# The first three attended blocks copied at other places of ScalarE's order, and the kernel's end dealt by token half with stores on two queues

## The edit

On ScalarE the attended copies of steps 0, 1 and 2 are taken out of the start of steps 0, 1 and 2 and put into the steps before them (-1, 0, 1); VectorE's matching subtractions move to the ends of those steps. In step -1 the values' copy and the probabilities' copy come ahead of `headT`. SyncE issues the load of weight chunk 10 ahead of a bounce read. At the end VectorE takes all four chunks of token half 0 and two of half 1, GpSimd two of half 1 (before: two of half 0), and TensorE begins the transposes of half 0 after VectorE's four. The stores of tiles 1, 3 and 5, which GpSimd adds, are issued by ScalarE, the other five by SyncE.

```diff
-        LAST_DOWN = (0, 1, 2, 3)
+        LAST_DOWN = ((0, 1, 2, 3), (0, 3, 1, 2))
...
 # SyncE, step(j)
+                if j == 0:
+                    group_chunk(10)
                 if 0 <= j + LEAD - 1 < STEPS:
                     bounce_read(j + LEAD - 1)
-                if j == 0:
-                    group_chunk(10)
...
             for t in range(T):
-                by_pool = sum(k <= t for k in OUT_POOL)
-                if t in OUT_POOL:
-                    sp.wait_ge(s_po, by_pool)
-                else:
-                    sp.wait_ge(s_add, DONE + t + 1 - by_pool)
-                sp.dma_start(out[t], resid[:, t, :]).then_inc(s_out, 16)
+                if t not in OUT_POOL:
+                    sp.wait_ge(s_add, DONE + t + 1 - sum(k <= t for k in OUT_POOL))
+                    sp.dma_start(out[t], resid[:, t, :]).then_inc(s_out, 16)
...
 # GpSimd
-            for e, (h, c) in enumerate(((0, 0), (0, 3))):
+            for e, (h, c) in enumerate(((1, 0), (1, 3))):
                 last_added(e, h, c)
...
 # ScalarE
+            def step_attended(j):
+                act.wait_ge(s_e, j + 1)
+                if j >= 1:
+                    act.wait_ge(s_f, j)
+                act.activation(aoT_hi[:], bank[6][:], ACT.Copy).then_inc(s_ah, 1)
+
+            def step_values_hi(i):
+                if i >= 1:
+                    act.wait_ge(s_e, i)
+                act.activation(vcur_hi[:], value_tile(i), ACT.Copy).then_inc(s_vh, 1)
+
+            def step_probs_hi(i):
+                act.wait_ge(s_br, 16 * (i + PLAG + 1))
+                if i >= 1:
+                    act.wait_ge(s_e, i)
+                act.activation(by_head(probT_hi[:]), landed(i + PLAG, 1), ACT.Copy).then_inc(s_pt, 1)
+
             def step(j, p):
...
-                if valid(j):
-                    ... # attended copy of j
+                if valid(j) and j > 2:
+                    step_attended(j)
...
                     done.then_inc(s_sq, 1)
+                if j in (-1, 0):
+                    step_values_hi(j + 2)
+                if j == -1:
+                    step_attended(0)
                 for n in EARLY_CHUNKS.get(j, ()) if p is None else ():
                     weight_hi(n, None)
                 for m in VALUES_AT.get(j, ()) if p is None else ():
                     copy_values(m)
+                if j == -1:
+                    step_probs_hi(1)
                 if p is not None or 0 <= j < STEPS - 10:
                     weight_hi(10 + j, p)
+                if j in (0, 1):
+                    step_attended(j + 1)
                 if valid(j + LEAD - 1):
                     ... # headT of j + LEAD - 1
-                if valid(j + 2):
-                    ... # values of j + 2
-                if valid(j + 2):
-                    ... # probabilities of j + 2
+                if valid(j + 2) and j not in (-1, 0):
+                    step_values_hi(j + 2)
+                if valid(j + 2) and j != -1:
+                    step_probs_hi(j + 2)
...
-            for e, (h, c) in enumerate(((0, 0), (0, 3))):
-                act.wait_ge(s_it, item(LAST, 13) + KT * h + LAST_DOWN.index(c) + 1)
+            for e, (h, c) in enumerate(((1, 0), (1, 3))):
+                act.wait_ge(s_it, item(LAST, 13) + KT * h + LAST_DOWN[h].index(c) + 1)
...
+            for e, t in enumerate(OUT_POOL):
+                act.wait_ge(s_po, e + 1)
+                act.dma_start(out[t], resid[:, t, :]).then_inc(s_out, 16)
...
 # VectorE
             for j in range(-LEAD, WARM):
                 step(j, None)
+                if j in (-1, 0, 1):
+                    step_attended_lo(j + 1)
...
-            for h, c in ((0, 1), (0, 2), (1, 0), (1, 1), (1, 2), (1, 3)):
-                dve.wait_ge(s_it, item(LAST, 13) + KT * h + LAST_DOWN.index(c) + 1)
+            for h, c in ((0, 0), (0, 1), (0, 2), (0, 3), (1, 1), (1, 2)):
+                dve.wait_ge(s_it, item(LAST, 13) + KT * h + LAST_DOWN[h].index(c) + 1)
...
 # TensorE
-                for c in LAST_DOWN:
+                for c in LAST_DOWN[h]:
...
-                    pe.wait_ge(s_tv, by_vector(LAST, 8) + 1 + (2, 6)[h])
-                    pe.wait_ge(s_pa, LAST)
-                    pe.wait_ge(s_pb, LAST)
+                    pe.wait_ge(s_tv, by_vector(LAST, 8) + 1 + (4, 6)[h])
+                    if h == 1:
+                        pe.wait_ge(s_pa, LAST)
+                        pe.wait_ge(s_pb, LAST)
```

More of the change, by code:

```diff
@@ L1401, in add_out, with step_attended_lo @@
                 dve.tensor_tensor(resid[:, j % T, :], bank[7][:], resid[:, j % T, :], ALU.add).then_inc(s_add, 1)
+            def step_attended_lo(j):
+                dve.wait_ge(s_ah, j + 1)
+                dve.tensor_tensor(aoT_lo[:], bank[6][:], as32(aoT_hi[:]), ALU.subtract).then_inc(s_al, 1)
             def early_lo(n):
@@ L1417, in step @@
                     add_out(j - 1, p)
-                if valid(j):
-                    dve.wait_ge(s_ah, at(p, j) + 1)
-                    dve.tensor_tensor(aoT_lo[:], bank[6][:], as32(aoT_hi[:]), ALU.subtract).then_inc(s_al, 1)
+                if valid(j) and j > 2:
+                    step_attended_lo(j)
                 if valid(j + 3):
```

## What the kernel has to compute

```python
def _L1_xattn_ref(...):
    q = (hidden_states @ q_proj_w.T).reshape(B, Q, 32, 128).transpose(0, 2, 1, 3)
    ...
    q = rmsnorm(q, q_norm_w)
    ...
    scores = jnp.einsum('bhqd,bhkd->bhqk', q, k) * scale + attention_mask
    attn = jax.nn.softmax(scores.astype(jnp.float32), axis=-1)
    out = jnp.einsum('bhqk,bhkd->bhqd', attn, v)
    return out.transpose(0, 2, 1, 3).reshape(B, Q, 32 * 128) @ o_proj_w.T

def _L1_ffn_ref(...):
    gate = jax.nn.silu(jnp.dot(x, gate_proj))
    up = jnp.dot(x, up_proj)
    return jnp.dot(gate * up, down_proj)

x = x + _L1_xattn_ref(_layernorm(x, axis=-1), ctx_4096, mask, ...)
x = x + _L1_ffn_ref(_layernorm(x, axis=-1), ...)
```

## Where the time went without the edit

| | |
|---|---|
| median of 3 runs | 837.85 us |
| profiled execution, its own time | 838.27 us |
| its span | 836.5 us |
| TensorE busy | 819.1 us, 98% of the span |
| VectorE, ScalarE, GpSimd busy | 68%, 64%, 66% |
| chain that ended last | PE 91%, DVE 3%, POOL 2%, ACT 2% |
| GpSimd subtraction `probT_lo` (L798), mean of one | 1291 ns |
| ScalarE exponentials (L1026), mean of one quarter | 362 ns |

### Profiler output for the unedited kernel

How to read it: one execution, slowest core, us unless ns; L and a number is a source line. 1 busy time by engine, 2 the same in 40 slices (tenths; PEclk the granted TensorE clock), 3 DMA queues, 4 the chain that set the end, 5 groups by cost and what they waited for, 6 DMA issues and landing times.

```text
span 836.5 us, 13343 instructions
## 1 busy us (share of the span) xinstructions
PE 819.1 (98%) x3952; PEld 676.3 (81%) x3952; DVE 565.4 (68%) x993; ACT 536.3 (64%) x1773; POOL 551.3 (66%) x555
## 2 busy tenths in 40 slices
PE   9999999999899999999999999999999999999995
PEld 7887888888788888888888888888887777777774
DVE  6516755433566666666666666666568899999996
ACT  4633652245677777777777777777677467677763
POOL 3432642322587777777777777777676268999996
PEclk9999999999999999999999999999999999999999
DMA  9412667105666666666667766666754023444302
GB/s 321 152 39 59 158 170 195 50 1 154 181 183 192 185 188 187 188 187 186 187 190 227 226 190 188 187 185 196 231 158 142 1 82 145 152 151 152 133 19 101
DMA packets 96199, 130.02 MB, mean 155 GB/s; under 512 B 25792, under 2 KB 68672, under 8 KB 96128
## 3 DMA queue, kind: packets, MB, share of 16 engines
q1 hardware_dynamic: 96128, 129.18, 51.5%
HBM read 90.08 MB, written 39.06 MB: 154 GB/s over the span
## 4 chain that ended last, share of the span: by engine, by line
PE 91%; DVE 3%; POOL 2%; ACT 2%; DMA 1%; issue 1%; SPq 0%; POOLq 0%; ACTq 0%; DVEq 0%
PE pair L1667 21%; PE pair L1669 21%; PE pair L1668 21%; PE pair L1835 9%; PE pair L1836 8%; PE pair L1929 6%; PE pair L1689 1%; PE pair L1731 1%; PE pair L1782 1%; PE pair L1759 1%; DVE kv L1267 1%; DMA land<-block_bounce 0%; DMA kv<-in_ctxT_dram 0%; DVE kv L1588 0%; DVE resid L1467 0%
## 5 line engine op out<-in xcount | busy, mean ns | idle before, releaser
L1667 PE MATMUL pair<-split,xnT_hi 128*128 128x512 f32 x288 | 112.5, 391 | 0.3 <-issue 0.3
L1669 PE MATMUL pair<-split,xnT_lo 128*128 128x512 f32 x288 | 112.1, 389 | 0.0
L1668 PE MATMUL pair<-split,xnT_hi 128*128 128x512 f32 x288 | 112.1, 389 | 0.0
L1005 ACT ACTIVATE headT<-land,wqk 128x512 f32<-128x512 f32 x62 | 44.9, 724 | 93.5 <-DMA land<-block_bounce 76.7
L1667 PE MATMUL pair<-split,aoT_hi 128*128 128x512 f32 x244 | 96.4, 395 | 0.5 <-DVE resid L1467 0.5
L1669 PE MATMUL pair<-split,aoT_lo 128*128 128x512 f32 x244 | 95.7, 392 | 0.0
L1668 PE MATMUL pair<-split,aoT_hi 128*128 128x512 f32 x244 | 95.4, 391 | 0.0
L1026 ACT ACTIVATE prob<-pair,nmax 128x128 f32<-128x128 f32 x244 | 85.9, 362 | 12.3 <-DVE nmax L1445 12.1
L1835 PE MATMUL pair<-xnT_hi,split 128*128 128x512 f32 x224 | 90.7, 405 | 2.0 <-DVE kv L1588 1.2
L774 POOL TENSOR_TENSOR prob<-prob,rinv 128x512 f32<-128x512 f32 x61 | 63.6, 1043 | 39.7 <-DVE rinv L1415 39.7
L1836 PE MATMUL pair<-xnT_lo,split 128*128 128x512 f32 x224 | 87.6, 391 | 0.0
(11 more groups left out here) (202 smaller groups left out, 2165.8 us busy)
## 6 DMA issues: line engine op xcount, KB each, us to landing
block_bounce<-tb SPq DMA_DIRECT2D x244, 128.0 KB, 2.3
land<-block_bounce SPq DMA_DIRECT2D x61, 512.0 KB, 3.4
raw<-in_wqo_dram SPq DMA_DIRECT2D x62, 256.0 KB, 3.0
kv<-in_ffn_w_dram SPq DMA_DIRECT2D x14, 768.0 KB, 4.4
kv<-in_ffn_z_dram SPq DMA_DIRECT2D x14, 768.0 KB, 5.7
kv<-key_bounce SPq DMA_DIRECT2D x32, 128.0 KB, 2.9
key_bounce<-tb SPq DMA_DIRECT2D x44, 64.0 KB, 2.1
resid<-in_x_dram SPq DMA_DIRECT2D x2, 1024.0 KB, 8.2
```

The costliest lines, as they stand in the source:

```text
L1667: pe.matmul(dst, l_hi, r_hi, start=first, stop=False)
L1668: pe.matmul(dst, l_hi, r_lo, start=False, stop=False)
L1669: return pe.matmul(dst, l_lo, r_hi, start=False, stop=last)
```

## Timing with the edit

About level: a run takes 0.48% less time than it did.

| | before | after |
|---|---|---|
| median | 838.57 us (10 runs) | 834.10 us (10 runs) |
| ratio to before, 95% interval | | 0.9952 (0.9943 to 0.9960) |
| span of the profiled execution | 836.5 us | 832.3 us |
| TensorE busy | 819.1 us | 818.4 us |
| wait ahead of the second attended block | 2.25 us | none that the profile lists |

The kernel is faster by 4.0 us by the ratio (3.4 to 4.8) and by 4.5 us by the medians. Of the spans' 4.16 us, 0.38 us stood there before the change acts (the first attended block starts at 217.61 us instead of 217.99).

A forecast was written before the change was run, and what follows sets the result against it. TensorE was taken to bound the attention, busy 98% of the span, and the DMA rate the final stores. Start 3.1 us plus end 1.6 us gave 4.7 us, 837.85 to 833.2 us, range 831.9 to 835.4.

The forecast's parts named there:

- The begin: Attention stage's start: removing TensorE's wait saves 1.65 us and keeping its clock high 1.5 us more, 3.1 us in all.
- the end: Kernel's last transposes and stores: eight stores end about 0.8 + 0.8 = 1.6 us earlier.
- a clock that still falls: TensorE after the second attended block's wait: if its clock still falls, the kernel takes 834.7 us instead of 833.2.
- The wait: TensorE ahead of the second attended block: it starts near 223.9 us instead of 225.56, saving 1.65 us.
- The clock: TensorE after that wait: remaining idle of about 0.65 us is short, so the clock stays high, 1.5 us more.
- The copies of steps 1 and 2: ScalarE: these copies wait for output products ahead of headT, but about 2 us remain before the next scores; no cost.
- The strongest way to the other side: Steps 5 and 6: headT behind attended copies delays the bounce, TensorE stalls and drops its clock, about 839 us; slower 0.03.
- the first tile: Kernel's end: transposes of half 0 start near 825.5 us, but VectorE is busy until 826.7; tile added 0.8 us earlier.
- the hole between stores: After the first store, SyncE waited over half a microsecond for GpSimd's tile; two queues close it, about 0.8 us.

## Afterwards

### Why the prediction was right in its sum and wrong in one term

**The outcome and its main cause.** A gain of 4.7 us was forecast, from 837.85 to 833.2 us; measured were 4.0 us by the ratio (0.9952, 0.9943 to 0.9960), 834.10 us against 838.57. It has two causes of nearly equal size. The attended copies that ScalarE takes earlier remove TensorE's 2.25 us wait at the begin of the attention stage, and in the trace 2.03 us of this part's gain last through the attention and 1.88 to the last down part; with only the edits of the begin the kernel took 836.61 us against 838.45 (ratio 0.9979). The dealing of the end by token half lets the transposes and so the stores begin earlier, and the kernel's end takes 14.01 us instead of 15.91; with only the edits of the end it took 837.18 us against 838.45 (ratio 0.9981).

**How far the sum was luck.** The begin was forecast at 3.1 us and gave about 2; the end was forecast at 1.6 us and gave 1.9. The two errors partly cancel. The measured 834.10 us also lies between the forecast 833.2 and the 834.7 that was named for a clock that still falls: the time alone would not have told the two apart, and only the trace shows that the clock stayed up.

**The wait.** It was said that the second attended block would start 1.65 us earlier, bound by headT and the scores behind the same landing. It started 1.95 us earlier against the first block (5.62 us instead of 7.57), with 0.43 us of new idle time ahead of the scores where 0.65 was estimated. The mechanism held but for the last link: the scores and the block overlapped, 0.91 us from start to start instead of 1.16, and what was ready last was GpSimd's low part of the probabilities, at 223.17 us, 0.06 us ahead of the block.

**The clock: the term that failed.** It was said that a short idle time leaves TensorE at full clock and that this is worth 1.5 us more, 3.1 us for the begin in all. The first half is shown: the granted clock in 226 to 230 us rose from 0.57 (3.4 us of it at the 1.2 GHz level) to 1.00, and with nine unused matmuls inside the unchanged wait it was 1.00 too, so it was the idleness that lowered it. The Trainium skill, "TensorE: Matmul & The Clock Gate", section "What's actually happening", says that the gate goes by how busy TensorE has been and knows two levels; the trace agrees, with 0.39 us matmuls at one and 0.63 us at the other. The second half is wrong as a sum. At the start of step 1 TensorE was 3.5 us ahead, 1.95 us by the wait and 1.57 by the clock, so both came in their size; but 1.5 us of them were given back in the next steps, and 2.03 us were left from the sixth attended block on. The forecast put this loss at nothing. The kernel before with only the wait filled, which has that clock gain and no other, was no faster than the kernel before by its runs (0.9993, 0.9984 to 1.0003). It has little slack behind the wait (an estimate from its trace lets at most 0.8 us through), and in the changed kernel a lower clock would also have delayed the second copy and headT, which follow the output product of step 0, by some 0.8 us (an estimate from its trace). So what the clock alone is worth in the changed kernel is not shown; shown is that the two together gave 2 us and not 3.1.

**Where the 1.5 us went.** The other engines of the first steps are tied to a loop of exponentials, block transposes, a write and a read through DRAM, and headT. That loop did not move up with TensorE: its read went out 6.39 us after the first attended block, in the kernel before 6.31. The third attended block waited for the low probabilities, whose read landed at 228.3 us (about 0.6 us lost). The next output product waited for VectorE's addition, and the product of step 2 for the low part of weight chunk 11 (about 0.5 us in all); the chunk had landed at 231.12 us, but GpSimd took it up at 233.49, behind its work for the same loop. The fifth block waited for the attended copy of step 3 (0.3 us). The forecast checked the slack of the next scores alone, not of every input of the next blocks.

**The load of weight chunk 10.** The forecast gave it no term. In the kernel before ScalarE waited 2.85 us for this chunk with headT behind it, so headT started at 229.19 us though its own read had landed at 227.99. With the load ahead of the read the wait is 0.39 us, and headT starts at 228.31 us, at its landing. The third block's low probabilities hang on this, so part of the begin's gain is likely the load's. Every kernel with early copies also has this edit; no run takes it alone, and the share stays open.

**The copies of steps 1 and 2.** It was said that to wait for output products ahead of headT costs nothing. For the second copy that holds: it was done at 227.63 us, before headT's read landed at 228.29. It also pays at the third block, which waited 1.98 us when only the first copy was early. How much of that lasts is not settled: 1.34 us stayed in that trace, 1.40 to 2.03 us in the three with all three copies early. The third copy does cost: ScalarE waited 2.37 us ahead of it, and with it back at its own step the loss of 0.3 us was gone from the trace (2.32 us kept). The timed runs of that kernel (0.9965, 0.9953 to 0.9977) show no gain, so its worth stays open.

**The strongest way to the other side.** Copies queued ahead of headT were to stall TensorE in each step and lower its clock, for 839 us. Of this only the third copy's effect came: headT of step 6 started at 235.46 us, 2.2 us after its landing, and TensorE lost 0.3 us by it. The other 1.2 us of the give-back came from the loop, and the clock stayed at full speed; in all 1.5 us were taken back, not 4.7.

**The end.** 1.6 us was forecast, 0.8 from the first tile and 0.8 from the hole between stores; 1.90 us was measured. The transposes start 1.42 us earlier against the last down part, 1.38 by the forecast's own numbers. The split was off: with the dealing alone and one store queue the end takes 14.53 us, so the dealing is worth 1.38 and the queue 0.52. What bounds one queue is not the first tile but GpSimd's first, which moved with the transposes: its store is followed by six more at the DMA rate. The Trainium skill, "DMA: Bandwidth & Descriptors", section "Issuing engines are not separate DMA queues", says that several issuing engines share the same 16 DMA engines and save only the time to issue. The trace agrees on the shared rate: over the stores behind each other it is 371 to 386 GB/s with two queues, and 362 to 405 with one. But what was saved is not issue time: it is SyncE's wait for tile 1, while tile 2 lay ready, and here the measurement decides.

### What to carry to other kernels

When one engine's wait is removed in a pipeline, take as gain only what the next inputs of every following step can keep up with. Here 1.5 of 3.5 us, the part beyond the slack of the loop through the other engines and DRAM, was given back in the first steps; a gain of clock is no exception to this. A copy moved up an engine's program order takes its wait along: look at what it waits for and at what now stands behind it. At a kernel's end with stores at the DMA rate, find the store that everything else queues behind and make its input earlier; a second issuing engine closed only the hole that an in-order wait had left, 0.52 us here.

### What was not expected of the hardware

An idle time of TensorE of 1.98 us, in step 1 of the kernel with only the first attended copy moved early, left the granted clock at 1.00. Idle times of 2.25 us, in step 0 of the kernel before, and of 2.43 us, in step 1 of the kernel before with its wait filled by matmuls, were followed by the lower level. And a single late bounce (a write that took 4.0 us to land instead of 2.2, so that the read behind it went out at 225.78 us instead of 224.30) turned a 1.5 us gain into a loss of 2.8 us in one execution, through the order of one engine's instructions.
